# Softmax maxima as three exact bf16 parts, normalisation behind them, and V by one full product in a decoder kernel

## The edit

Each maximum is split: the f32 value, minus its upper 16 bits read as bf16, gives the second part, and the same once more the third; two new VectorE operations on 128x16 elements do that, each after a semaphore. The product with the selector reads the upper halves of all three parts, in bf16, so that one product adds them up; the selector has -1 in the rows of all three. The transposition of `mx` waits for the last part. VectorE's normalisation of tile t+6 moves from ahead of the reductions to behind the subtractions. V of a tile is projected by one 128x128 product in place of eight small ones; the rows of V then lie by sequence and position, and four ScalarE copies of 64x64 elements, in place of two of 64x128, move them to the partitions in which the product with the exponentials wants them.

```diff
--- before.py
+++ after.py
@@ -66,7 +66,8 @@
     c[:, C_KM:C_KM + NPQ] = p[:, None] // (2 * HD) % NPQ == np.arange(NPQ)[None, :]
     for b in range(2):
         for g in range(NPQ):
-            c[p % QUARTER == NPQ * b + g, C_SEL + P * b + S * g:C_SEL + P * b + S * g + S] = -1.0
+            for part in range(3):
+                c[p % QUARTER == 2 * NPQ * part + NPQ * b + g, C_SEL + P * b + S * g:C_SEL + P * b + S * g + S] = -1.0
     for g in range(NPQ):
         for h2 in range(2):
             first = C_OZ + QROWS * h2 + 2 * HD * g + HD * h2
@@ -673,13 +674,21 @@
         rank_w = GROUP * E
         ps_r = ps_j[:, 3 * P:3 * P + rank_w + E]
         names = ["consts", "product", "t_done", "mt_done", "xct_sb", "proj_done", "q_sb", "k_sb", "km_done", "v_sb",
-                 "visit_done", "max_done", "exp_done", "av_done", "rden", "norm_done", "y_done", "biased", "x_done"] + [
+                 "visit_done", "max_done", "max_mid", "max_low", "exp_done", "av_done", "rden", "norm_done", "y_done", "biased", "x_done"] + [
                  "rstats", "rmv", "rve", "rpow", "rprod", "rshift", "rtail", "rxn", "rt_done", "l_done", "lg_sb", "order",
                  "ex_out", "ranks", "rk_sb", "scattered", "totals"] * route + ["ctx_in"] * cross + ["mask_in", "mb"] * masked
         s = {n: k.sem(f"{tag}_{n}") for n in names}
         ident = k.const[:, C_ID:C_ID + P]
         qmask = k.const[:, C_QM:C_QM + 2]
         kmask = k.const[:, C_KM:C_KM + NPQ]
+
+        def upper(parts):
+
+            return parts[:, :, :].bitcast(BF16).rearrange("p j (c two) -> p j c two", two=2)[:, :, :, 1]
+
+        def upper_of(rows):
+
+            return rows.bitcast(BF16).rearrange("p (c two) -> p c two", two=2)[:, :, 1]
 
         def number(t, seg):
 
@@ -802,10 +811,6 @@
                             ps_s[:, 2 * hf:2 * hf + 2, 0:256].rearrange("p j (c x) -> p j c x", x=S), axis=AX.X,
                             op=ALU.max).then_inc(s["max_done"], 1)
 
-                    if live(t + 6):
-                        wait(dve, s["t_done"], t + 5)
-                        layernorm_scale(nc, dve, k, tile_of(t + 6, seg), ln, xn[r % 2][:, :], ready_at=t + 7
-                                        ).then_inc(ln["normed"], 1)
                     if live(t + 3):
                         dve.wait_ge(s["visit_done"], visits(t, seg, span))
                         wait(dve, s["mt_done"], t + 3)
@@ -813,6 +818,14 @@
                         if live(t + 2):
                             dve.wait_ge(s["exp_done"], 2 * t + 5)
                         largest(1)
+                        dve.wait_ge(s["max_done"], 2 * t + 8)
+                        nc.vector.tensor_tensor(mx[:, :, 4:8], mx[:, :, 0:4], upper(mx)[:, :, 0:4], ALU.subtract).then_inc(s["max_mid"], 1)
+                        dve.wait_ge(s["max_mid"], t + 4)
+                        nc.vector.tensor_tensor(mx[:, :, 8:12], mx[:, :, 4:8], upper(mx)[:, :, 4:8], ALU.subtract).then_inc(s["max_low"], 1)
+                    if live(t + 6):
+                        wait(dve, s["t_done"], t + 5)
+                        layernorm_scale(nc, dve, k, tile_of(t + 6, seg), ln, xn[r % 2][:, :], ready_at=t + 7
+                                        ).then_inc(ln["normed"], 1)
                     if routed(t - 1, seg):
                         dve.wait_ge(s["rstats"], n)
                         wait(dve, s["rxn"], n - 2)
@@ -1029,11 +1042,11 @@
                                                  bias=qb[:, number(t + 5, seg), h2:h2 + 1],
                                                  scale=qmask[:, h2:h2 + 1]).then_inc(s["q_sb"], 1)
                         for g2 in range(NPQ):
-                            rows = slice(S * g2, S * g2 + S)
-                            out = vz[(r + 1) % RING][rows, :, :].rearrange("p m (h c) -> p m h c", h=2)
-                            nc.scalar.activation(out[:, :, :, 2 * HD * g2:2 * HD * g2 + HD],
-                                                 ps_j[rows, 2 * P:3 * P].rearrange("p (m h d) -> p m h d", m=8, h=2),
-                                                 ACT.Copy).then_inc(s["v_sb"], 1)
+                            for b in range(2):
+                                out = vz[(r + 1) % RING][S * g2:S * g2 + S, 4 * b:4 * b + 4, :].rearrange("p j (h c) -> p j h c", h=2)
+                                v_in = ps_j[S * b:S * b + S, 2 * P:3 * P].rearrange("p (j g h d) -> p j g h d", j=4, g=NPQ, h=2)
+                                last = nc.scalar.activation(out[:, :, :, 2 * HD * g2:2 * HD * g2 + HD], v_in[:, :, g2, :, :], ACT.Copy)
+                            last.then_inc(s["v_sb"], 1)
                     if routed(t - 1, seg):
                         q = (r + 1) % 2
                         act.wait_ge(s["rshift"], n)
@@ -1114,8 +1127,8 @@
                             for j in range(4):
                                 rows = slice(QUARTER * j, QUARTER * j + QUARTER)
                                 last = nc.tensor.matmul(
-                                    ps_s[:, j, 256 + P * b:256 + P * b + P], k.const[rows, C_SEL + P * b:C_SEL + P * b + P],
-                                    xcts[(r + 1) % 2][rows, MT:MT + P], start=False, stop=b == 1)
+                                    ps_s[:, j, 256 + P * b:256 + P * b + P], upper_of(k.const[rows, C_SEL + P * b:C_SEL + P * b + P]),
+                                    upper_of(xcts[(r + 1) % 2][rows, MT:MT + P]), start=False, stop=b == 1)
                     if new or old:
                         last.then_inc(s["visit_done"], 1)
 
@@ -1159,14 +1172,7 @@
                         wait(pe, s["k_sb"], t + 5)
                         wait(pe, s["q_sb"], 2 * t + 10)
                         wait(pe, s["v_sb"], 2 * t + 10)
-                        for b in range(2):
-                            for c in range(4):
-                                rows = slice(QUARTER * c, QUARTER * c + QUARTER)
-                                first = kv + S * b + QUARTER * (c % 2)
-                                nc.tensor.matmul(
-                                    ps_j[rows, 2 * P + S * b:2 * P + S * b + S].rearrange("p (j d) -> p j d", j=4),
-                                    xct[:, first:first + QUARTER],
-                                    w[:, 2, :].rearrange("p (j g d) -> p j g d", j=4, g=NPQ)[:, :, c // 2, :], start=True, stop=True)
+                        nc.tensor.matmul(ps_j[:, 2 * P:3 * P], xct[:, kv:kv + P], w[:, 2, :], start=True, stop=True)
                         nc.tensor.matmul(ps_j[:, P:2 * P], w[:, 1, :], xct[:, kv:kv + P], start=True, stop=True)
                         nc.tensor.matmul(ps_j[:, 0:P], w[:, 0, :], xct[:, XN:XN + P], start=True, stop=True
                                          ).then_inc(s["proj_done"], 1)
@@ -1184,7 +1190,7 @@
                         pe.wait_ge(s["rxn"], n - 1)
                         nc.tensor.transpose(ps_m[:, RT:RT + P], xn2[:, :], ident).then_inc(s["rt_done"], 1)
                     if live(t + 3):
-                        pe.wait_ge(s["max_done"], 2 * t + 8)
+                        pe.wait_ge(s["max_low"], t + 4)
                         nc.tensor.transpose(ps_m[:, MT:MT + P], mx[:, :, :].rearrange("p j c -> p (j c)"), ident
                                             ).then_inc(s["mt_done"], 1)
                     if routed(t - 3, seg):
```

## What the kernel has to compute

```python
q = (query @ Wq + bq)   # 16 heads of 8 features
k = (key @ Wk + bk)
v = (value @ Wv + bv)
scores = einsum('bhqd,bhkd->bhqk', q, k) / sqrt(8)     # L1_xattn also masks keys
attn = softmax(scores, axis=-1)
out = einsum('bhqk,bhkd->bhqd', attn, v) @ Wo + bo
x = x + out
```

## Baseline

| what | value |
|---|---|
| median of 3 runs | 1599.07 us (1596.82 to 1603.76) |
| profiled execution: its own time | 1604.31 us |
| profiled execution: span | 1602.5 us |
| PE / PEld busy | 1453.2 us (91%) / 1189.0 us (74%) |
| DVE / ACT / POOL busy | 1107.4 us (69%) / 1028.6 us (64%) / 756.0 us (47%) |
| mean granted TensorE clock, share of full speed | 0.972 |

### One profiled run, no edit

One profiled execution on the slowest core, in us unless ns is written; L12 is line 12 of the kernel. 1 busy time (PEld: TensorE's weight loads), 2 busy tenths in 40 slices (PEclk: granted clock), 3 DMA queues, 4 the chain that ended last, 5 costly groups with the idle time before them and its releaser, 6 DMA issues. The chain is left out here.

```text
span 1602.5 us, 74456 instructions
## 1 busy us (share of the span) xinstructions
PE 1453.2 (91%) x27803; PEld 1189.0 (74%) x27804; DVE 1107.4 (69%) x3445; ACT 1028.6 (64%) x2819; POOL 756.0 (47%) x2066
## 2 busy tenths in 40 slices
PE   6999599999989999999999998888898987499997
PEld 4777388888864444458888887777777776499997
DVE  5888567777768888867777776667777776344443
ACT  6998277777757877876776776666666665133332
POOL 3553144444433443434444443557777776444443
PEclk9999599999999999999999999999999999699999
DMA  7992000000000000000000000111111111377674
GB/s 200 396 398 102 9 18 21 20 19 21 21 6 1 0 0 0 0 1 4 4 4 4 4 4 21 26 28 35 38 39 36 38 38 28 122 228 229 227 229 145
DMA packets 85366, 110.87 MB, mean 69 GB/s; under 512 B 33682, under 2 KB 62501, under 8 KB 85102
## 3 DMA queue, kind: packets, MB, share of 16 engines
q1 hardware_dynamic: 80494, 98.01, 19.1%
q0 software_dynamic: 4320, 8.53, 1.5%
q10 hardware_dynamic: 288, 0.50, 0.1%
HBM read 63.34 MB, written 44.12 MB: 67 GB/s over the span
## 5 line engine op out<-in xcount | busy, mean ns | idle before, releaser
L983 ACT ACTIVATE sx_pt<-sx_ps_s 128x512 f32<-128x512 f32 x384 | 228.6, 597 | 169.3 <-DVE sx_mx L800 107.5
L944 POOL TENSOR_TENSOR sx_km<-sx_kt,const_sb 128x128 f32<-128x128 f32 x384 | 145.8, 399 | 393.7 <-ACT sx_kt L1009 285.4
L800 DVE TENSOR_REDUCE sx_mx<-sx_ps_s 128x8 f32<-128x512 f32 x384 | 247.2, 684 | 15.4 <-PE sx_ps_s L1116 10.0
L415 DVE TENSOR_SCALAR sx_xn<-x_sb,sx_ln_mv,sx_ln_r 128x128 f32<-128x128 f32 x192 | 66.7, 347 | 217.2 <-POOL sx_ln_r L967 217.1
L822 DVE RECIPROCAL sx_rden<-sx_ps_o 128x128 f32<-128x128 f32 x192 | 180.8, 942 | 6.0 <-PE sx_ps_o L1135 6.0
L1376 PE MATMUL sx_ps_s<-w1t,ffn_xdt 128*128 128x512 f32 x384 | 175.5, 592 | 0.0
L1028 ACT ACTIVATE sx_qm<-sx_ps_j,sx_qb,const_sb 128x128 f32<-128x128 f32 x384 | 153.7, 455 | 0.0
L1099 PE MATMUL sx_ps_s<-sx_km,sx_qm 32*128 32x128 f32 x3072 | 141.3, 298 | 0.1
L1024 ACT ACTIVATE sx_xct<-sx_ps_m 128x256 f32<-128x256 f32 (+3 forms) x203 | 96.0, 473 | 57.9 <-PE sx_ps_m L1188 40.3
L1130 PE MATMUL sx_ps_o<-sx_pt,sx_vz 128*32 128x64 f32 x6144 | 126.0, 223 | 0.6 <-DVE sx_ot L836 0.6
L1135 PE MATMUL sx_ps_o<-sx_pt,const_sb 128*32 128x128 f32 x3072 | 121.8, 273 | 2.8 <-issue 2.8
(11 more groups left out here) (249 smaller groups left out, 3709.0 us busy)
## 6 DMA issues: line engine op xcount, KB each, us to landing
exp_w1b<-in_L_ffn_w_dram SPq DMA_DIRECT2D x71, 512.0 KB, 3.7
x_sorted<-no_row SPq DMA_DIRECT2D x1, 34320.0 KB, 94.9
sx_cn<-in_ctx_dram SPq DMA_DIRECT2D x128, 64.0 KB, 2.0
exp_xg<-x_sorted SPq DMA_DIRECT2D x71, 66.0 KB, 2.5
sx_mi<-in_mask_BxSxS_ik_dram SPq DMA_DIRECT2D x128, 32.0 KB
out_dram<-exp_y,exp_token POOLq DMA_INDIRECT x71
x_sorted<-x_sb,place POOLq DMA_INDIRECT x64, 2.4
x_sb<-in_x_dram SPq DMA_DIRECT2D x1, 512.0 KB, 5.0
```

The costliest lines, as they stand in the source:

```text
L800: nc.vector.tensor_reduce(mx[:, 2 * hf:2 * hf + 2, 0:4], ps_s[:, 2 * hf:2 * hf + 2, 0:256].rearrange("p j (c x) -> p j c x", x=S), axis=AX ...
L944: last = nc.gpsimd.tensor_tensor(km[(r + 1) % RING][:, b, :, :], kt[:, b, :].unsqueeze(1).broadcast_to([P, NPQ, S]), kmask.unsqueeze(2).br ...
L983: nc.scalar.activation(pt[r % 2][:, 2 * hf:2 * hf + 2, :, :, :].rearrange("p j b h q -> p j (b h q)"), ps_s[:, 2 * hf:2 * hf + 2, 256:512] ...
```

## On the chip

Change in run time: +5.8%.

The changed kernel takes 1694.0 us (1692.36 to 1695.83) against 1600.62 us of the kernel before: 1.0585 times as long, 95% interval 1.0557 to 1.0612, so 93 us slower. The forecast was 1608 us, with a range from 1560 to 1635 us. The granted TensorE clock is as before (0.968 against 0.972 of full speed), so it is no part of the difference.

A forecast was written before the change was run, and what follows sets the result against it. TensorE looked like the bound, but ScalarE's loop of nearly equal length was expected to decide: +0.14 us less 0.05 us slack, 0.09 us times 128 tiles, 12 us on 1599, about 1610; predicted 1608 us, range 1560 to 1635.

The forecast's parts named there:

- The step that failed: ScalarE's copy of the transposed maxima (xct): claimed to start 0.18 us earlier, from 0.58 us won and 0.4 us lost.
- 0.58 us won by reductions: VectorE, ahead of normalisation: reductions end 1.30 us after the exponential's start instead of 1.88 us, 0.58 us less.
- 0.4 us lost to the subtractions: VectorE, behind the second half of the reduction: two dependent subtractions, estimated at 0.2 us each, 0.4 us.
- The mechanism that held: ScalarE's loop between exponentials, nearly as long as TensorE's tile: net +0.14 us, less slack 0.09 us, times 128 tiles.
- its terms, 0.60 and 0.65: First segment: the exponential runs 0.60 us, then the reduction's second half takes 0.65 us; given as 1.30 us.
- V's four copies: ScalarE: four copies of 64 elements at 0.22 us, 0.88 us against 0.56 us for two, 0.32 us more.
- The 4.01 us a tile: TensorE, first softmax segment: groups follow without a gap, one tile every 4.01 us, so it looks like the bound.
- about 0.05 us of slack: Present slack taken off the net +0.14 us a tile, leaving 0.09 us times 128 tiles, 12 us.
- The other side: Subtractions and small copies overlap, keeping 0.3 of TensorE's 0.5 us in 128 tiles: 1560 us; faster given 0.33.
- taken as even: Third, masked segment: the longer VectorE series and the shorter product were taken to balance, no net change.

## Looking back

### Why the prediction was wrong

**The main cause.** The change closes a loop in which nothing overlaps: first exponential, second half of the reduction, the two subtractions of the split, normalisation, three transpositions, copy, Q, V, next exponential. It takes 4.95 us in the first softmax segment, where a turn took 4.12 us before, and 4.55 against 4.15 us in the second. With normalisation alone taken out of this loop, between the two halves of the reduction where VectorE idles 0.56 us, the kernel took 1617.3 us instead of 1694.0: 77 of the 93 us. With V's eight small products and two copies put back instead it took 1641.0 us, 53 us less; the two overlap, and with both it took 1589.8 us.

Two of the three parts cost nothing by themselves. Normalisation behind the reductions, put alone into the kernel before, gave 1594.0 us, and V's product and four copies alone 1589.0 us, both a little under the 1600 to 1603 us of that kernel. The split was not run alone, but added to each of these it cost about 50 us: 1594.0 became 1641.0, and 1589.0 became 1643.8 (the changed kernel with normalisation back in front of the reductions). A turn of the first segment grew by 0.34 and 0.33 us. Behind the reductions the subtractions lengthen the loop above. In front of them the trace shows another loop that they lengthen, which was there before: normalisation, reductions, reciprocal and statistics on VectorE, then the root on GpSimd, for which normalisation waits 0.83 us in each turn. That the split would cost as much in the untouched kernel is likely by this, and not shown.

**The step that failed.** The forecast said that the copy of the transposed maxima starts 0.18 us earlier than before: 0.58 us won by reductions that no longer stand behind normalisation, 0.4 us lost to the subtractions. It counted normalisation as gone from the way. But it had only changed sides. In TensorE's program the transpositions of normalised x and of ctx stand ahead of that of the maxima, and in the trace it starts them in that order (406.23, 406.37 and 406.48 us), though the maxima were ready 0.85 us before the last of these; all three leave in one ScalarE copy. So normalisation behind the subtractions still holds up the maxima. The last subtraction ended 1.73 us behind the start of the exponential (forecast 1.70), and the copy started at 2.95 us instead of the 2.19 us that the forecast implies (2.37 - 0.18): 0.76 us a turn, 64 x 0.76 = 49 us in the first segment, which grew by 47.8 us. In the second, which has no ctx to transpose, the maxima's transposition started 0.54 us behind the last subtraction.

**The mechanism that held.** ScalarE's loop from exponential to exponential, and not TensorE, bounds the changed kernel, as forecast. The second half of the reduction ended 1.32 us behind the start of the exponential (1.30 forecast, though its terms, 0.60 and 0.65, add up to 1.25). The two subtractions took 0.21 and 0.17 us (0.2 each forecast), V's four copies 0.91 us (0.88). The 4.01 us a tile that the forecast read is one turn of the kernel before; the median of its first segment is 4.12 us. The forecast of 1608 us is near the 1617.3 us of the changed kernel with normalisation out of the way, which is the loop that it had added up; there the copy came 2.22 us behind the exponential.

**The slack.** The forecast allowed about 0.05 us of slack for longer V copies in the kernel before. With V's part alone they cost nothing. The page before had a sign of it: the exponentials waited 107.5 us in all for the reductions, 0.56 us for each of 192 tiles.

```profile
L983 ACT ACTIVATE sx_pt<-sx_ps_s 128x512 f32<-128x512 f32 x384 | 228.6, 597 | 169.3 <-DVE sx_mx L800 107.5
```

In the changed kernel the first reduction no longer waits for normalisation, and that slack is gone: there the second half of the reduction waits 0.56 us for the exponential, and putting V's eight products and two copies back gives 53 us.

**The other side.** The forecast's way to a faster kernel was 0.3 us of TensorE's work kept in a turn, 1560 us in all. The nearest to it is the changed kernel with normalisation between the halves and V's eight products and two copies put back: turns of 3.88 and 3.84 us, 0.24 and 0.31 us under those before, and 1589.8 us in all. How much of that is the split's shorter product and how much the new place of normalisation was not run apart. The third segment was taken as even and is 15.5 us longer. The runs point to the split: in each of the five kernels that have the split it is 3.9 to 15.5 us longer than before, and in the two that have only the other order or only V's part it is 2 to 3 us shorter. Its turns seem to hang on VectorE's series up to the mask for the scores, which the subtractions lengthen; that was only argued from the trace.

**TensorE's busy time.** It fell from 91% to 83% of the span while the kernel got slower, so it did not tell what bounds the kernel. The Trainium skill (Perfetto Trace Analysis, Identifying the Most-Contended Engine) calls matmul busy time no good measure of how close a kernel is to roofline, the limit that the peak rates set, and names the share of peak arithmetic and the weight-load time instead. The trace agrees: weight loads were 74% busy before, and with TensorE's work unchanged, normalisation moved behind the reductions alone brought a turn of the second segment from 4.15 to 3.97 us.

### What to carry to other kernels

When an operation is moved off a chain, follow its result to its consumer: if an in-order queue or a shared copy puts it ahead of the chain's next link, it is still on the chain. Add up the whole loop after the change, from an operation to itself one turn later over all engines, with the waits of the kernel before taken out one by one, and look for an idle stretch on the moved operation's engine; here it was 0.56 us between two halves of a reduction. Parts that are free alone can lose beside another: the new order of normalisation and V's part each cost nothing in the kernel before, and about 50 us each (1643.8 and 1641.0 to 1694.0 us) once the split and the other part were in. So try every part alone and in pairs; here the split alone is the run that is missing.

### What the runs showed of the hardware

Normalisation, one VectorE operation on 128x128 f32, took two lengths. Groups of VectorE in the first segment, of the changed kernel and of the changed kernel with V's eight products and two copies put back (count, busy us, mean ns):

```profile
L416 DVE TENSOR_SCALAR sx_xn<-x_sb,sx_ln_mv,sx_ln_r 128x128 f32<-128x128 f32 x40 | 21.2, 531 | 0.3 <-issue 0.3
```

```profile
L416 DVE TENSOR_SCALAR sx_xn<-x_sb,sx_ln_mv,sx_ln_r 128x128 f32<-128x128 f32 x38 | 13.1, 346 | 0.3 <-issue 0.3
```

In the first segment of the changed kernel GpSimd's product for K, two instructions of 128x128 f32 (`sx_km`), starts 0.05 us behind normalisation in nearly every turn. With V's eight products and two copies put back it starts 0.39 us behind it or later in nearly every turn, after normalisation has ended. 0.19 us a turn is 12 us of the first segment.

The eight traces together show a pattern. Where one of the two GpSimd instructions started between 0.07 us ahead of normalisation and 0.06 us behind it (70 times, in five of the kernels), it took 0.40 to 0.41 us, nearly always its usual 0.40, and normalisation took 0.43 to 0.55 us and ended 0.08 to 0.09 us behind it. Where it started 0.11 to 0.18 us behind (60 times, in three kernels, nearly all in the changed kernel's second segment), normalisation kept its 0.34 to 0.35 us, and the GpSimd instruction grew to between 0.42 and 0.48 us, ending 0.59 to 0.60 us behind normalisation's start whenever it had started itself. So the one waits for the other, and which one waits changes between starts 0.06 and 0.11 us apart. The Trainium skill (SBUF — State Buffer, Who interferes with whom) tells of a pair of ports that VectorE and GpSimd share: when VectorE runs in a mode that needs both ports, whoever issues first holds the pair for the whole instruction, and the other is blocked. The lengths agree with such a lock, but the recorded starts do not say who got it: GpSimd went first with a start up to 0.06 us behind. No run here moved the GpSimd product by itself, so that the ports are the cause is not shown.
